# Four graph layers: two layer norms applied at evacuation instead of ahead of the products, with a new order of work

**Trace summary.** One profiled execution on the slowest core, in us unless ns is written; L12 is line 12 of the kernel. 1 busy time (PEld: TensorE's weight loads), 2 busy tenths in 40 slices (PEclk: granted clock), 3 DMA queues, 4 the chain that ended last, 5 costly groups with the idle time before them and its releaser, 6 DMA issues.

```text
span 1375.8 us, 32640 instructions
## 1 busy us (share of the span) xinstructions
PE 1290.7 (94%) x9577; PEld 1111.6 (81%) x9577; DVE 1075.6 (78%) x3291; ACT 956.0 (69%) x2806; POOL 550.1 (40%) x1221
## 2 busy tenths in 40 slices
PE   4799999999999999999999999999999999999985
PEld 3678888888888888888888888888888888888863
DVE  2568878888887887887888878888888778888873
ACT  3467767777777777777777777677777777777753
POOL 3034434344443444443334444344444434444432
PEclk8899999999999999999999999999999999999997
DMA  6000000000000000000000010000001000000000
GB/s 192 11 16 25 24 16 16 23 17 24 24 15 24 16 21 19 24 24 15 24 16 16 24 24 20 19 16 23 17 24 24 15 24 16 19 21 24 16 8 8
DMA packets 44292, 32.51 MB, mean 24 GB/s; under 512 B 8176, under 2 KB 43120, under 8 KB 44272
## 3 DMA queue, kind: packets, MB, share of 16 engines
q1 hardware_dynamic: 42688, 31.47, 8.1%
q0 software_dynamic: 176, 0.52, 0.2%
q10 hardware_dynamic: 1408, 0.27, 0.1%
HBM read 23.87 MB, written 8.39 MB: 23 GB/s over the span
## 4 chain that ended last, share of the span: by engine, by line
PE 29%; POOL 22%; issue 19%; DVE 16%; ACT 9%; POOLq 1%; ACTq 1%; DVEq 0%; DMA 0%; SPq 0%
POOL rs L1520 9%; PE PS L400 4%; PE PS L522 4%; PE PS L401 4%; PE PS L404 4%; POOL rs L1526 3%; POOL rs L1516 3%; DVE ysb L1287 3%; PE PS L532 3%; POOL ys L1533 3%; ACT qk L817 2%; DVE ysb L1279 2%; DVE st L1291 2%; DVE ys L1169 2%; POOL gate L1541 2%
## 5 line engine op out<-in xcount | busy, mean ns | idle before, releaser
L1520 POOL TENSOR_TENSOR rs<-rs,mhalf 128x1 f32<-128x1 f32 x320 | 180.0, 562 | 25.4
L834 ACT ACTIVATE prob<-PS,neg_max 128x128 f32<-128x128 f32 x512 | 179.5, 413 | 1.8 <-DVE neg_max L1145 1.8
L1158 DVE SCALAR_TENSOR_TENSOR prob<-prob,rl,gate 128x128 f32<-128x128 f32 x512 | 160.1, 372 | 0.2
L852 ACT ACTIVATE x<-ysb,rs 128x256 f32<-128x256 f32 x128 | 78.3, 612 | 104.3 <-POOL rs L1526 104.3
L478 PE MATMUL PS<-xT_hi,wqk_hi 128*128 128x256 f32 x512 | 139.5, 294 | 9.0 <-DVE wk_lo L1071 4.8
L1574 POOL TENSOR_TENSOR z<-z,bk_bc 128x256 f32<-128x256 f32 x64 | 48.1, 751 | 236.7 <-ACT z L902 236.7
L479 PE MATMUL PS<-xT_hi,wqk_lo 128*128 128x256 f32 x512 | 136.4, 287 | 0.0
L834 ACT ACTIVATION_READ_ACCUMULATOR prob<-PS,neg_max 128x1 f32 x512 | 129.8, 253 | 0.0
L1516 POOL TENSOR_TENSOR rs<-mv,eps_c 128x1 f32<-128x1 f32 x256 | 54.2, 212 | 186.3 <-DVE mv L1081 186.3
L1192 DVE SCALAR_TENSOR_TENSOR hid<-PS,Dn,b_bc 128x512 f32<-128x512 f32 x64 | 48.1, 751 | 82.8 <-PE PS L404 82.8
L478 PEld LDWEIGHTS PS<-xT_hi,wqk_hi 128*128 128x128 f32 x512 | 99.9, 195 | 11.3 <-issue 5.0
(11 more groups left out here) (213 smaller groups left out, 4280.8 us busy)
## 6 DMA issues: line engine op xcount, KB each, us to landing
xin<-in_x_dram SPq DMA_DIRECT2D x32, 256.0 KB, 2.8
out_dram<-xout SPq DMA_DIRECT2D x32, 256.0 KB, 2.2
adj_in<-in_adj_dram SPq DMA_DIRECT2D x32, 128.0 KB, 2.1
wrow<-in_adj_dram SPq DMA_DIRECT2D x32, 128.0 KB, 4.6
wqkv_raw<-in_L_gnn_W_qkv_dram SPq DMA_DIRECT2D x1, 1536.0 KB, 7.7
w_raw<-in_L_gnn_W_dram SPq DMA_DIRECT2D x3, 512.0 KB, 11.9
mask_bc<-in_nodemask_dram SPq DMA_DIRECT2D x32, 32.0 KB, 2.9
wk_raw<-in_L_gnn_Wk_dram SPq DMA_DIRECT2D x3, 256.0 KB, 8.7
```

The costliest lines, as they stand in the source:

```text
L834: last = act.activation(prob[:, t, h, :], PS[:, bank, k * P:(k + 1) * P], ACT.Exp, bias=neg_max[:, t, h:h + 1], accum_out=row_sum[:, t, h: ...
L852: act.activation(dst, src, ACT.Identity, scale=rs[:, n, g, 1:2], bias=rs[:, n, g, 0:1]).then_inc(done, 1)
L1158: last = dve.scalar_tensor_tensor(prob[:, t, h, :], prob[:, t, h, :], rl[:, t, h:h + 1], gate[:, t], ALU.mult, ALU.add)
L1520: return pool.tensor_tensor(rs[:, n, g, 1:2], rs[:, n, g, 0:1], mhalf[:], ALU.pow)
```

**Timings so far.**

| what | value |
|---|---|
| time, median of 3 runs | 1377.84 us (1376.25 to 1380.79) |
| the profiled execution's own time | 1377.72 us |
| its span in the profile | 1375.8 us |
| granted TensorE clock, mean | 0.983 of full speed |
| ScalarE busy | 956.0 us, 69% |
| GpSimd busy | 550.1 us, 40% |
| instructions | 32640 |

**Task.**

```python
x = _layernorm(x + L0(x, nodemask, adj, adj, W_qkv, W_out, b_out))   # stage 1: attention, 8 heads
x = _layernorm(x + L1(x, adj, W1, b1, gamma, beta, W2, b2))          # stage 2: hypergraph convolution
x = _layernorm(x + L2(x, adj, Wv, bv, aw, ab, Wk, bk))               # stage 3
x = _layernorm(x + L3(x, adj, W))                                    # stage 4

def L2(X, A, ...):
    Xw = X @ Wv + bv
    sj, si = Xw @ aw[:d, 0], Xw @ aw[d:, 0]
    alpha = A * exp(leaky_relu(sj[:, None, :] + si[:, :, None] + ab[0], 0.2))
    T = alpha / (alpha.sum(-1, keepdims=True) + 1e-12)
    H, Xk = 0, X
    for k in range(3):
        H, Xk = H + Xk @ Wk[k] + bk[k], T @ Xk
    return relu(H)

def L3(x, adj, W):
    agg = (adj @ x) / max(adj.sum(-1), 1e-6)
    return relu(concat([x, agg]) @ W.T)
```

**Modification.** A layer norm is a subtraction of the row's mean and a multiplication by a scale for each node. In stages 3 and 4 the mean now comes out through the weights, which are centred over their input features in the set-up, and the node scale is multiplied in where the product is read from PSUM. The transposes read the unscaled sum `ysb`; `x2` and `x3` are still made, for the residuals alone. The addition of `bk_bc` to z0 and the low part of y for the second graph move from GpSimd to VectorE. The order of the work on TensorE, ScalarE, VectorE and GpSimd and nearly all PSUM banks are changed too. The core of the diff:

```diff
         def xT2_(j):
             for g in range(G):
-                pe.wait_ge(act_x2, j * G + g + 1)
+                pe.wait_ge(dve_y1, j * G + g + 1)
...
-                                        x2[:, g, c * P:(c + 1) * P], ident[:])
+                                        ysb[:, g, c * P:(c + 1) * P], ident[:])
         def xT3_(j, g):
-            pe.wait_ge(act_x3, j * G + g + 1)
+            pe.wait_ge(dve_y2, j * G + g + 1)
...
-                last = pe.transpose(... x3[:, g, c * P:(c + 1) * P], ident[:])
+                last = pe.transpose(... ysb[:, g, c * P:(c + 1) * P], ident[:])
# TensorE, group()
             if F:
                 qk_(i, 2)
-            if B:
                 after(pe, dve_o3, 2, s - 2, 2)
+                qk_(i, 3)
+            if B:
                 h_(j, 0)
-            if F:
-                qk_(i, 3)
-            if B:
+                after(pe, dve_ax, 2, s - 1, 2)
                 h_(j, 1)
             if F:
-                after(pe, act_qk, 4, s, 3)
                 S_(i, 0)
...
                 hw_(j, 1)
+            if F:
+                v_(i, 0)
+            if B:
+                after(pe, dve_hw, 2, s - 1, 2)
                 y1_(j, 0)
+                after(pe, act_exp, 4, s, 2)
                 y1_(j, 1)
             if F:
-                v_(i, 0)
-                after(pe, dve_y1, 2, s - 1, 2)
                 v_(i, 1)
+            if B:
+                after(pe, act_exp, 4, s, 4)
+                xT2_(j)
+            if F:
+                PT_(i, 0)
             if L:
+                after(pe, act_v, 2, s, 2)
                 xT0_(n)
             if B:
-                xT2_(j)
-            if F:
-                after(pe, act_exp, 4, s, 2)
-                PT_(i, 0)
-            if B:
                 Z_(j, 0)
-                after(pe, act_v, 2, s, 1)
-                si_(j, 0)
                 after(pe, act_PT, 2, s, 1)
                 Z_(j, 1)
-                after(pe, act_v, 2, s, 2)
+                si_(j, 0)
                 si_(j, 1)
             if F:
                 PV_(i, 0)
+            if L:
+                after(pe, act_E, 4, s - 1, 2)
+                qk_(n, 0)
             if B:
                 T1_(j, 0)
             if L:
-                after(pe, act_E, 4, s - 1, 4)
-                after(pe, act_v, 2, s, 2)
-                qk_(n, 0)
+                qk_(n, 1)
             if B:
                 T1_(j, 1)
             if F:
+                after(pe, dve_Y, 2, s - 1, 1)
                 PT_(i, 1)
             if B:
-                after(pe, act_qk, 4, s + 1, 1)
                 T2_(j, 0)
...
# ScalarE
-        def Z01_(j, g):
+        def Z1_(j, g):
             act.wait_ge(pe_Z01, j * G + g + 1)
-            act.activation(z01[:, g].rearrange("p t d -> p (t d)"), PS[:, bank_Z01[g], :], copy)\
-                .then_inc(act_Z01, 1)
+            act.wait_ge(pool_rs1, j * G + g + 1)
+            act.activation(z01[:, g, 1], PS[:, bank_Z01[g], D:2 * D], copy, scale=rs[:, NORM1, g, 1:2]).then_inc(act_Z1, 1)
         def Z2_(j, g):
             act.wait_ge(pe_Z2, j * G + g + 1)
-            act.wait_ge(dve_sj, j * G + g + 1)
-            act.activation(z2[0][:, g, 0:D], PS[:, bank_Z2[g], 0:D], copy).then_inc(act_Z2, 1)
+            act.wait_ge(pool_rs1, j * G + g + 1)
+            act.activation(z2[0][:, g, 0:D], PS[:, bank_Z2[g], 0:D], copy, scale=rs[:, NORM1, g, 1:2]).then_inc(act_Z2, 1)
...
# ScalarE, group()
             if F:
-                mask_(i)
                 qk_(i, 2)
                 qk_(i, 3)
+                mask_(i)
...
# VectorE
+            def centre_w3():
+                dve.wait_ge(ld_w3, 16)
+                dve.tensor_reduce(w3m[:], w3_raw[:].rearrange("p o (t f) -> p o t f", t=2), AX_X, ALU.add).then_inc(set_small, 1)
+                dve.wait_ge(set_small, 1)
+                dve.tensor_scalar(w3m[:], w3m[:], -1.0 / D, None, ALU.mult).then_inc(set_small, 1)
+                dve.wait_ge(set_small, 2)
+                settle(dve)
+                for o in range(DC):
+                    for t in range(2):
+                        half = w3_raw[:, o, t * D:(t + 1) * D]
+                        dve.tensor_scalar(half, half, w3m[:, o, t:t + 1], None, ALU.add).then_inc(set_w3c, 1)
+            def centre_wk():
+                dve.wait_ge(set_pe, SET_WK)
+                for c in range(DC):
+                    dve.tensor_tensor(wk_raw[:, 0:2, c, :], wk_raw[:, 0:2, c, :],
+                                      PS[:, bank_wk01, :].rearrange("p (k d) -> p k d", k=2), ALU.add).then_inc(set_wkc, 1)
+                for c in range(DC):
+                    dve.tensor_tensor(wk_raw[:, 2, c, :], wk_raw[:, 2, c, :], PS[:, bank_wk2, 0:D], ALU.add).then_inc(set_wkc, 1)
...
             def Z_(g):
                 dve.wait_ge(pe_Z2, j * G + g + 1)
-                dve.tensor_tensor(sji[:, g], PS[:, bank_Z2[g], D:D + 4], gate_c[:], ALU.add).then_inc(dve_sj, 1)
+                dve.wait_ge(pool_rs1, j * G + g + 1)
+                dve.scalar_tensor_tensor(sji[:, g], PS[:, bank_Z2[g], D:D + 4], rs[:, NORM1, g, 1:2], gate_c[:],
+                                         ALU.mult, ALU.add).then_inc(dve_sj, 1)
+            def z0_(g):
+                dve.wait_ge(pe_Z01, j * G + g + 1)
+                dve.wait_ge(pool_rs1, j * G + g + 1)
+                dve.scalar_tensor_tensor(z01[:, g, 0], PS[:, bank_Z01[g], 0:D], rs[:, NORM1, g, 1:2], bk_bc[:],
+                                         ALU.mult, ALU.add).then_inc(dve_z0, 1)
-            def Yl_():
-                low_part(yT[1][:, 0], yv[:, 0], yT[0][:, 0], act_Y, j * G + 1, dve_Yl)
+            def Yl_(g):
+                low_part(yT[1][:, g], yv[:, g], yT[0][:, g], act_Y, j * G + g + 1, dve_Yl)
...
# GpSimd
-            def z0_(g):
-                pool.wait_ge(act_Z01, j * G + g + 1)
-                pool.tensor_tensor(z01[:, g, 0], z01[:, g, 0], bk_bc[:], ALU.add).then_inc(pool_z0, 1)
-            def Yl_():
-                pool.wait_ge(act_Y, j * G + 2)
-                pool.tensor_tensor(yT[1][:, 1], yv[:, 1], yT[0][:, 1].bitcast(F32), ALU.subtract)\
-                    .then_inc(pool_Yl, 1)
```

More of the change, by code:

```diff
@@ L176, in gnn_stack_kernel @@
         wji = at("wji", [P, 2, DC])
+        mean_w = at("mean_w", [P, P])
+        w3m = at("w3m", [P, DC, 2])
         bprod = at("bprod", [P, 2, D])
@@ L184, in gnn_stack_kernel @@
         bA, bB, bD, bC, bE, bP, bQ, bR = range(8)
[L185 to L195, removed]
-        bank_hT = (0, 4)
[L197 to L207, removed]
+        bank_wk01, bank_wk2 = 6, 4
+        bank_adjT = 6
+        bank_xT0 = 0
+        bank_qk = (4, 0, 3, 0)
+        bank_v = (4, 0)
+        bank_AT = 4
+        bank_S = (2, 6)
+        bank_PT = (1, 2)
+        bank_PV = (6, 6)
+        bank_y0 = (5, 2)
+        bank_ax = (2, 7)
+        bank_h = (4, 7)
+        bank_hT = (0, 4)
+        bank_y1 = (1, 3)
+        bank_xT2 = 7
+        bank_Z01 = (6, 7)
+        bank_Z2 = (3, 2)
+        bank_si = (4, 1)
+        bank_T1 = (3, 1)
+        bank_T2 = (7, 1)
+        bank_xT3 = (2, 1)
+        bank_Z3 = (5, 7)
+        bank_T3 = (6, 0)
+        bank_hw = (5, 1)
         def sem(name):
@@ L228, in gnn_stack_kernel @@
         set_small = sem("set_small")
+        set_mean = sem("set_mean")
+        set_w3c = sem("set_w3c")
+        set_wkc = sem("set_wkc")
+        set_wjc = sem("set_wjc")
         x_in, a_in, m_in, w_in, y_out = (sem(n) for n in ("x_in", "a_in", "m_in", "w_in", "y_out"))
@@ L293, in gnn_stack_kernel @@
                            (set_pe, SET_W3)))
[L294 to L297, removed]
         FIRST_DERIVED = len(splits)
@@ L301, in gnn_stack_kernel @@
             splits.append((w2c[:, k], w2t[0][:, k], w2t[1][:, k], None, (set_w2c, k + 1)))
+        FIRST_ON_POOL = len(splits)
+        for k in range(2):
+            splits.append((wk_raw[:, k], wk01[0][:, :, k, :], wk01[1][:, :, k, :], None, (set_wkc, 2)))
+        splits.append((wk_raw[:, 2], wk2[0][:, :, 0:D], wk2[1][:, :, 0:D], None, (set_wkc, 4)))
+        POOL_SPLITS = range(FIRST_ON_POOL, len(splits))
         for a, factor in ((D, None), (D + 2, SLOPE)):
-            splits.append((wji[:].rearrange("p t c -> p c t"), wk2[0][:, :, a:a + 2], wk2[1][:, :, a:a + 2], factor, (set_wji, 1)))
+            splits.append((wji[:].rearrange("p t c -> p c t"), wk2[0][:, :, a:a + 2], wk2[1][:, :, a:a + 2], factor, (set_wjc, 1)))
         N_SPLITS = len(splits)
         N_COPIES = 3
-        N_SMALL = 4
+        N_SMALL = 6
         xg = x.rearrange("g n d -> n g d")
@@ L453, in set_up @@
                 last.then_inc(set_pe, 1)
+                pe.wait_ge(set_mean, 1)
+                pe.wait_ge(ld_wk, 48)
+                for c in range(DC):
+                    pe.matmul(PS[:, bank_wk01, :], mean_w[:], wk_raw[:, 0:2, c, :], start=(c == 0), stop=(c == DC - 1))
+                for c in range(DC):
```

(182 more changed lines are left out.)

94 lines of the change are left out of this document (42 added, 52 removed).

**Outcome.** The edit saved 4.7% of the run time.

The kernel takes 1313.78 us after the change (median of four runs, 1311.21 to 1316.66) and 1379.05 us before it on the same chip (1376.25 to 1380.79): a ratio of 0.953, 95% interval 0.950 to 0.956. That is 65 us faster, with a forecast of 20 us. The profiled execution took 1311.29 us, its span is 1309.3 us.

A forecast was written before the change was run, and what follows sets the result against it. The prediction took TensorE, busy 94% of the span, to bound the loop: 1378 - 24 (waits removed) + 4 (set-up) = 1358 us, with VectorE's added 44 us mostly absorbed; range 1332 to 1388 us.

The forecast's parts named there:

- together about 24 us can be won: TensorE's waits for the normalised tiles (13.1 and 3.2 us) and for `hw` (7.3 us) vanish, about 24 us.
- only what TensorE waits for: No product leaves the loop, so the change can win at most TensorE's idle time, about 85 us.
- TensorE bounds the loop.: In the loop, TensorE was taken as the limit, busy 94% of the span, with VectorE at 78%.
- The transposes' waits go away, since the norm runs beside the products.: Stages 3 and 4: transposing raw sums removes waits of 13.1 and 3.2 us; statistics on GpSimd needed only at evacuation.
- The wait for `hw` goes, because the first value product stands ahead of it.: TensorE's stage 2 products: the 7.3 us wait should go, with `v_(i, 0)` now ahead of it.
- The wait of the scores stays.: TensorE's 12.1 us wait stays: `mask_` and the `qk_` copies still queue on ScalarE behind `out_`, which awaits stage 4's norm.
- VectorE gets 44 us, mostly absorbed.: Two `z0_` and one `Yl_` add 1.37 us per iteration, 44 us in all, on VectorE; most absorbed at 78% busy.
- The case against: VectorE's in-order queue carries the chain, its 1.37 us wholly on the path: 1402 us; slower by over 0.3% had chance 0.24.
- The set-up costs 4 us, the last group is even.: Set-up gains about eight VectorE operations, 4 us; the last group saves about what new waits cost elsewhere.

**Why the forecast of 20 us missed a gain of 65 us.**

**Main cause.** The kernel became 65 us faster because two halves of the change remove together what neither removes alone. With the norm behind the products but the old order and banks, the kernel took 1375.4 us, ratio 1.000 (0.999 to 1.001). With the new order but the transposes waiting for the normalised tile again, it took 1719.6 us, ratio 1.249. With both it takes 1313.8 us. Together they turn a loop whose ending chain was 29% TensorE into one where it is 88%, and the iteration from 40.50 into 38.50 us: 58 of the 66.5 us that the profiled span fell by. Inside the new order one exchange could be priced: with the first value product put back behind the two products of `hw`, the kernel took 1348.3 us, 35 us more. The z0 and y operations on VectorE are worth about 10 us: with them back on GpSimd it took 1323.7 us. Which other parts of the order count, on which engine, was not separated; the kernel with the norm moved in the old order also kept ScalarE's old order, with the scalings for the residuals (0.63 us an iteration) on its chain.

**The term that was mis-sized: "together about 24 us can be won".** It added up three waits of TensorE from the idle column, and held that the change could only win what TensorE waits for, about 85 us in all. The transposes' waits and the wait for `hw` did go, so the direction was right; three things were wrong.
- The idle column undercounts a wait. A matmul's end is modelled, so the drain before a wait counts as busy: where the transposes stood 0.65 us from start to start, 0.48 was shown; where the product of `hw` was made to wait again, 0.82 was shown and the period grew by 1.06. Over the whole kernel idle time fell by 27 us, near the 24 forecast, and "busy" time by 39 us for the same products in the loop: the step "only what TensorE waits for" left out the larger part. The two kinds of transposes and the product of `hw`, whose waits went, make 17 of the 39 us (94.1 to 77.1). The transposes of `sji`, ahead of which no wait is shown, make 6.6 more (18.8 to 12.2). That all of the 39 us was hidden waiting is not shown. The Trainium skill, "Perfetto Trace Analysis", section "Identifying the Most-Contended Engine", says that matmul busy time is a poor measure of the distance to the roofline, since matmuls are pipelined, and names the share of the weight loads, beside MFU, as the one to use. This trace agrees: the weight loads took 1111.6 us before and 1112.7 after, and their share rose from 81% to 85%.
- It credited the transposes' waits as time won by themselves. Taking them away alone won nothing: the scores then waited 17.1 us instead of 12.1, and the last product of stage 4 8.0 us. The chain that ended last in the old kernel ran through TensorE (29%), GpSimd (22%), VectorE (16%) and ScalarE (9%), and a busy share of 94% hid that. The same shows in the smallest edit: the mask's copy swapped behind two others in the kernel before cut the wait that it was aimed at by 1.5 us, raised two others by 2.9 and 4.4, and gave a ratio of 1.003.
- Not all of the 24 us lay in the loop. Behind its last store, where the last two groups are finished, the transposes waited 6.3 us and the product of `hw` 0.6.

**"TensorE bounds the loop."** Not before the change: it was busy 94%, but 29% of the chain. After it, yes.

**"The transposes' waits go away, since the norm runs beside the products."** Right, and needed more than it was thought. In the new order the node scale is ready 2.4 us after the transposes begin; made to wait, they cost 248 us of idle time, and products behind such a wait ran at a lower granted clock (0.66 over the 4.5 us behind one).

**"The wait for `hw` goes, because the first value product stands ahead of it."** Right in the new layout (35 us lost without it), and wrong for that order by itself: in the old layout, with the norm behind the products, the same exchange cost 36 us, because the next value product shares a PSUM bank with the second product of `hw` and came too early (1.35 us, 31 times). This exchange thus needs other banks.

**"The wait of the scores stays."** Wrong: 12.1 us became 1.7. The mask's copy behind the others did not do it alone: with that swap alone in the old kernel the wait was still 10.6 us. In the new order, from the timelines of one iteration, the second graph's stage-4 statistics come 2.11 us behind the start of the last pass of stage 4's product instead of 2.55, the scale follows earlier with them, and the mask's 0.68 us no longer stand ahead of the two copies. How much of this each part gives was not separated.

**"VectorE gets 44 us, mostly absorbed."** It got the operations, and its busy time fell by 5 us, from 1075.6 to 1070.5. The operations that ran beside GpSimd's became shorter (last section), by 14.7 us for the blends and 11.1 for the second sum. The 44 us was also too high: with z0 and y back on GpSimd in the new order VectorE's busy time was 29 us lower, although the rows of the two make 44 there too. Records of successive VectorE operations overlap (in the kernel after one runs from 703.52 to 704.20 us and the next starts at 704.12), so an operation adds less to the busy time than its own length. With z0 and y back on GpSimd no blend took over 388 ns, against up to 837 in the kernel before: in the new order GpSimd's additions no longer fall beside them. The case against, that VectorE's queue would carry the chain (1402 us), did not come: VectorE has 2% of the chain.

**"The set-up costs 4 us, the last group is even."** The head, set-up included, grew by 1.8 us; what follows the last store of the loop shrank by 10.1. The forecast gave it nothing. Of the 10.1 us, 7.3 lie in the last group, which has no other group beside it: the last two stores are 39.5 us apart before and 32.2 after. In the whole stretch TensorE's idle time fell by 6.2 us, and the transposes' waits for the normalised tile had made 6.3 there. With the norm moved in the old order the stretch was 7.0 us shorter in the profile, but the median of that kernel shows no gain.

**Open:** what the new banks give apart from the new order; the one exchange tried in the old banks met a bank's guard, and otherwise order and banks were moved together. Open is also what the order on ScalarE, VectorE and GpSimd gives apart from that on TensorE.

**What to carry to other kernels.**

In a loop over several in-order engines, look at the share of the ending chain that the busiest engine has, before adding up its waits: at 29% the removal of a wait gave nothing (1375.4 us), while in the new order a wait put back cost more than the idle column shows (1.06 us of the period for 0.82). Order and dependency can then be one change that has to be tried as one: its halves measured 0% and 25% slower, and one exchange of products also needed other PSUM banks. Price it by the loop's period, from a once-per-iteration instruction, and not by the idle time of TensorE.

**What the runs showed of the hardware.**

A GpSimd operation slows VectorE's while both run. In the timeline of the kernel before, four blends take 1.11 us alone and 1.62 us with GpSimd's addition of 0.77 us beside them:

```profile
699.83 1.11 DVE L1158 SCALAR_TENSOR_TENSOR prob<-prob,rl,gate 128x128 f32<-128x128 f32 x4
...
703.57 1.62 DVE L1158 SCALAR_TENSOR_TENSOR prob<-prob,rl,gate 128x128 f32<-128x128 f32 x4
...
704.01 0.77 POOL L1574 TENSOR_TENSOR z<-z,bk_bc 128x256 f32<-128x256 f32 x1 [4.92 <-ACT z L902]
...
710.84 0.74 POOL L1578 TENSOR_TENSOR yT_lo<-yv,yT_hi 128x256 fp32r<-128x256 f32 x1 [2.88 <-ACT yT_hi L924]
...
711.07 0.79 DVE L1287 SCALAR_TENSOR_TENSOR ysb<-ysb,x 128x256 f32<-128x256 f32 x1
...
713.14 0.43 DVE L1287 SCALAR_TENSOR_TENSOR ysb<-ysb,x 128x256 f32<-128x256 f32 x1
```

The second sum takes 0.79 us beside GpSimd's low part and 0.43 alone. The groups by form (busy us, mean ns of one, idle before), before and then after:

```profile
L1158 DVE SCALAR_TENSOR_TENSOR prob<-prob,rl,gate 128x128 f32<-128x128 f32 x512 | 160.1, 372 | 0.2
...
L1287 DVE SCALAR_TENSOR_TENSOR ysb<-ysb,x 128x256 f32<-128x256 f32 x64 | 38.3, 598 | 2.2
```
```profile
L1210 DVE SCALAR_TENSOR_TENSOR prob<-prob,rl,gate 128x128 f32<-128x128 f32 x512 | 145.4, 346 | 1.4
...
L1346 DVE SCALAR_TENSOR_TENSOR ysb<-ysb,x 128x256 f32<-128x256 f32 x64 | 27.2, 425 | 0.0
```

The Trainium skill, "GPSIMD Engine Reference", section "1. Specifications", says that GpSimd shares its SBUF interfaces with VectorE, with contention for VectorE instructions that have two SBUF inputs, among others. The trace agrees, with 0.4 to 0.5 us for each overlap; it is paid only where the two meet in time (a blend took up to 837 ns in the kernel before and up to 392 after).

After an idle stretch of TensorE of over 3 us the granted clock was lower. In the new order with the norm ahead of the transposes, it was 1.00 while TensorE was busy (2.4 GHz), and 0.66 over the 4.5 us behind an idle stretch of 3.3 us, a mix of 2.4 and 1.2 GHz; over the whole kernel it was 0.893, against 0.987 in the kernel after. So that wait cost more than its own length. The waits of about half a microsecond in the kernel before left the clock at 1.00 (from 80 to 680 us).
